# One kernel of a six-part decoder: the products of the Mamba states with C move to GpSimd, the decays to PSUM, and two turns of a loop become one program

**Trace summary.** One profiled execution on the slowest core, in us unless ns is written; L12 is line 12 of the kernel. 1 busy time (PEld: TensorE's weight loads), 2 busy tenths in 40 slices (PEclk: granted clock), 3 DMA queues, 4 the chain that ended last, 5 costly groups with the idle time before them and its releaser, 6 DMA issues. The chain is left out here.

```text
span 1755.9 us, 23022 instructions
## 1 busy us (share of the span) xinstructions
PE 1401.4 (80%) x8604; PEld 876.3 (50%) x8604; DVE 1137.2 (65%) x2287; ACT 790.7 (45%) x1982; POOL 179.8 (10%) x148
## 2 busy tenths in 40 slices
PE   5556659998999879889755665799988988798795
PEld 5222225776666546456531222367765655574573
DVE  5699976113687778367438999731157867773863
ACT  0643205342576256556526332144326744566663
POOL 0000010002000033033010000100020001410410
PEclk9778877999799789979967888689988998899898
DMA  6200000010000000001020000001100000000000
GB/s 277 72 0 1 0 1 24 28 37 9 1 1 1 1 18 20 1 13 25 1 86 0 0 1 0 1 25 37 37 1 1 1 1 7 19 14 6 19 13 13
DMA packets 14230, 35.69 MB, mean 20 GB/s; under 512 B 1569, under 2 KB 6049, under 8 KB 13858
## 3 DMA queue, kind: packets, MB, share of 16 engines
q1 hardware_dynamic: 10274, 27.86, 4.5%
q10 hardware_dynamic: 3840, 6.29, 1.6%
HBM read 22.61 MB, written 5.24 MB: 16 GB/s over the span
## 5 line engine op out<-in xcount | busy, mean ns | idle before, releaser
L642 ACT ACTIVATE scratch<-scratch,a_neg 128x512 f32<-128x512 f32 x128 | 90.6, 720 | 163.6 <-DVE scratch L703 156.0
L581 PE MATMUL psum<-scratch,w_const 128*128 128x512 f32 x256 | 154.6, 738 | 8.1 <-DVE scratch L710 8.1
L895 ACT ACTIVATE scratch<-psum,w_experts 128x512 f32<-128x512 f32 x144 | 98.3, 686 | 136.5 <-PE psum L851 133.0
L575 PE MATMUL psum<-scratch,cb 96*128 96x512 bf16 x128 | 52.8, 445 | 124.2 <-DVE scratch L710 106.5
L703 DVE TENSOR_TENSOR_SCAN scratch<-scratch 128x512 f32<-128x512 f32 x128 | 146.3, 1200 | 0.0
L940 DVE SCALAR_TENSOR_TENSOR y<-psum,comb,y 128x128 f32<-128x128 f32 x128 | 36.0, 344 | 169.4 <-PE psum L875 169.4
L875 PEld LDWEIGHTS psum<-expert_weights,scratch 128*128 128x128 f32 x1152 | 134.3, 192 | 16.7 <-issue 16.3
L851 PE MATMUL psum<-xT,expert_weights 128*128 128x512 f32 x288 | 136.8, 610 | 0.2
L875 PE MATMUL psum<-expert_weights,scratch 128*128 128x128 f32 x1152 | 135.2, 275 | 0.0
L498 POOL TENSOR_SCALAR rstd<-mv 128x4 f32<-128x4 f32 x28 | 6.4, 230 | 1209.7 <-DVE mv L485 1209.7
L1381 ACT ACTIVATE scratch<-psum,mx 128x128 f32<-128x128 f32 x256 | 90.3, 376 | 88.4 <-DVE mx L1472 88.4
(11 more groups left out here) (227 smaller groups left out, 3034.9 us busy)
## 6 DMA issues: line engine op xcount, KB each, us to landing
expert_weights<-in_expert_weights SPq DMA_DIRECT2D x18, 512.0 KB, 3.6
scratch<-scratch ACTq DMA_DIRECT2D x48, 128.0 KB, 2.3
folded_products<-scratch SPq DMA_DIRECT2D x8, 512.0 KB, 2.7
folded<-folded_products SPq DMA_DIRECT2D x8, 512.0 KB, 4.0
w_local<-in_local SPq DMA_DIRECT2D x1, 3122.0 KB
scratch<-in_cross SPq DMA_DIRECT2D x1, 2624.5 KB, 8.9
x<-in_x SPq DMA_DIRECT2D x4, 256.0 KB, 4.2
out<-x SPq DMA_DIRECT2D x4, 256.0 KB, 2.6
```

Of the source, the lines that this page charges most:

```text
L581: ins = pe.matmul(sum_banks[c], ident, t.m.hC[:, 2 * ((n - 1) % 2) + c, :], start=(n == 1), stop=(n == NS))
L642: act.activation(t.m.dA[:, i % 4, :], t.m.delta[:, c, :], ACT.Exp, scale=a_neg[:, c, n:n + 1])\
L895: act.activation(t.m.hid[:, k % 2, f, :], t.a.take(), ACT.Gelu_apprx_tanh, bias=W("experts", "b1")[:, c:c + 1]).then_inc(t.s["a_freed"], 1)
```

**Old kernel.**

- time, median of 3 runs: 1751.31 us (1746.21 to 1763.45)
- time of the profiled execution, and its span: 1757.51 us, 1755.9 us
- PE busy: 1401.4 us (80%)
- DVE busy: 1137.2 us (65%)
- ACT busy: 790.7 us (45%)
- POOL busy: 179.8 us (10%)
- granted TensorE clock, mean: 0.877 of full speed

**Computes.**

```python
def _selective_scan(u, delta, A, Bm, Cm, Dv):
    def step(h, inp):
        d_t, b_t, c_t, u_t = inp
        dA = jnp.exp(d_t[..., None] * A)
        dBu = d_t[..., None] * b_t[:, None, :] * u_t[..., None]
        h = dA * h + dBu
        y_t = jnp.einsum('bdn,bn->bd', h, c_t)
        return (h, y_t)
    ...
x = _layernorm(x + _L0_attn_ref(x, ...))    # Mamba
x = _layernorm(x + _L0_xattn_ref(x, ...))   # cross attention, 16 heads
x = _layernorm(x + _L0_ffn_ref(x, ...))     # a shared expert and 8 routed ones
x = _layernorm(x + _L1_attn_ref(x, ...))    # window attention
x = _layernorm(x + _L1_xattn_ref(x, ...))   # cross attention
x = _layernorm(x + _L1_ffn_ref(x, ...))     # two local-attention layers
```

**Modification.** The product of the states with C is issued by GpSimd instead of VectorE. GpSimd reads C from an SBUF tile of two buffers (Cs), to which ScalarE copies it from PSUM. The decay goes to one PSUM bank of each lane in place of four SBUF tiles; the bank comes from the ring that B and C used, which is left with one bank in this stage. dBu and the states get two buffers each. The loop, its barrier and the clearing in it are gone: each lane runs two rows in one program, with the order tables made anew over both rows (tables not shown; they are about twice as long). All nine experts' weights stay in SBUF and are loaded once; the last layernorm writes to the tile xT, from which the row is stored, while the next row is loaded to x.

```diff
-        ps = [dict(a=bank[i:i + 2], s=bank[i:i + 2], s2=psum[:, i:i + 2], v=bank[i + 2:i + 4], o=bank[i + 3:i + 4]) for i in (0, 4)]
+        ps = [dict(a=bank[i:i + 2], s=bank[i:i + 2], dA=bank[i + 3], s2=psum[:, i:i + 2], v=bank[i + 2:i + 4], o=bank[i + 3:i + 4]) for i in (0, 4)]
...
-        NE = 3
-        we = sb("expert_weights", [P, NE, 2 * FF])
+        we = sb("expert_weights", [P, E + 1, 2 * FF])
...
+            m.out = m.xT[:, :].rearrange("p (t d) -> p t d", t=NT)
...
             m.u, m.zs, m.delta, m.du = (carve(i, NB, T) for _ in range(4))
-            m.dA = carve(i, 4, T)
+            m.hs = carve(i, 2, NB, T)
             early = used[i]
-            m.dBu, m.hs, m.hC = carve(i, 2, T), carve(i, 2, T), carve(i, 4, T)
+            m.dBu0, m.Cs, m.hC = carve(i, 2, T), carve(i, 2, T), carve(i, 4, T)
             m.mid = carve(i, T // 2).bitcast(BF16)
             m.parts = carve(i, T // 2).bitcast(BF16)
+            m.dBu = (m.dBu0, carve(i, 2, T))
...
         def mamba_tensor(t):
             pe = t.eng
             yield
+            if t.row:
+                pe.wait_ge(t.s["v_freed"], t.v.at)
+                pe.wait_ge(t.s["o_freed"], t.o.at)
+            t.v.use(2)
             t.w(t.s["rms_ready"])
...
             sum_banks = [t.a.banks[0], t.a.banks[1]]
+            t.v.use(1)
             for n in range(NS + 1):
                 if n < NS:
                     for which in (n, NS + n):
...
                                   start=True, stop=True).then_inc(t.s["v_filled"], 1)
                 if n >= 1:
                     yield
-                    pe.wait_ge(t.s["v_freed"], t.v.at - (2 if n < NS else 0))
+                    t.w(t.s["state_ready"])
                     for c in range(NB):
                         ins = pe.matmul(sum_banks[c], ident, t.m.hC[:, 2 * ((n - 1) % 2) + c, :],
                                         start=(n == 1), stop=(n == NS))
...
                         ins.then_inc(t.s["states_used"], 1)
...
         def mamba_scalar(t):
             act = t.eng
             yield
+            t.v.use(2)
+            if t.row:
+                act.wait_ge(t.s["stored"], 16 * t.row)
             t.w(t.s["x_loaded"], 16)
...
+            act.wait_ge(t.s["soft_ready"], 2 * t.row + 1)
             act.activation(t.m.delta[:, :, :], t.m.sp1[:, :, :], ACT.Ln, bias=one).then_inc(t.s["soft_ready"], 1)
+            t.skip(v=1)
+            bank_freed = t.v.at
+            t.v.use(1)
             for n in range(NS):
                 for c in range(NB):
                     i = NB * n + c
                     yield
                     if i == 0:
+                        if t.row:
+                            t.w.count(t.s["decay_used"], 1)
+                            t.w.count(t.s["state_ready"], 2)
                         t.w(t.s["delta_ready"])
-                    if i >= 4:
+                        act.wait_ge(t.s["v_freed"], bank_freed)
+                    else:
                         t.w(t.s["decay_used"])
-                    act.activation(t.m.dA[:, i % 4, :], t.m.delta[:, c, :], ACT.Exp, scale=a_neg[:, c, n:n + 1])\
+                    act.activation(t.ps["dA"], t.m.delta[:, c, :], ACT.Exp, scale=a_neg[:, c, n:n + 1])\
                         .then_inc(t.s["decay_ready"], 1)
-            t.skip(v=1 + 2 * NS, o=1)
-            t.v.use(1)
+                t.skip(v=1)
+                yield
+                if n >= 2:
+                    t.w(t.s["state_ready"])
+                act.activation(t.m.Cs[:, n % 2, :], t.v.take(), ACT.Copy).then_inc(t.s["v_freed"], 1)
+            t.skip(o=1)
 
         def mamba_vector(t):
             dve = t.eng
             yield
+            t.v.use(2)
             t.w(t.s["rstd_ready"])
             for i in range(NT):
                 ins = dve.tensor_scalar(t.m.y[:, i, :], t.m.x[:, i, :], t.m.rstd[:, i:i + 1], None, ALU.mult)
...
             yield from t.w.step(dve.tensor_tensor(t.m.delta[:, :, :], t.m.delta[:, :, :], t.m.sp2[:, :, :], ALU.add))
             dve.tensor_tensor(t.m.du[:, :, :], t.m.delta[:, :, :], t.m.u[:, :, :], ALU.mult).then_inc(t.s["delta_ready"], 1)
+            t.v.use(1)
             for n in range(NS):
                 yield
                 if n == 0:
                     t.w(t.s["delta_ready"])
+                    if t.row:
+                        t.w.count(t.s["state_ready"], 2)
+                if n >= 2:
+                    dve.wait_ge(t.s["decay_used"], NB * (NS * t.row + n - 1))
                 bank = t.v.take().rearrange("p (o z) -> p o z", o=1).to_broadcast([P, NB, T])
-                dve.tensor_tensor(t.m.dBu[:, :, :], t.m.du[:, :, :], bank, ALU.mult).then_inc(t.s["v_freed"], 1)
+                dve.tensor_tensor(t.m.dBu[n % 2], t.m.du[:, :, :], bank, ALU.mult).then_inc(t.s["v_freed"], 1)
                 for c in range(NB):
-                    i = NB * n + c
                     yield
                     if c == 0:
                         dve.wait_ge(t.s["v_freed"], t.v.at)
+                        if n >= 2:
+                            t.w(t.s["state_ready"])
                     t.w(t.s["decay_ready"])
-                    dve.tensor_tensor_scan(t.m.hs[:, c, :], t.m.dA[:, i % 4, :], t.m.dBu[:, c, :], 0.0, ALU.mult, ALU.add)\
+                    dve.tensor_tensor_scan(t.m.hs[:, n % 2, c, :], t.ps["dA"], t.m.dBu[n % 2][:, c, :], 0.0, ALU.mult, ALU.add)\
                         .then_inc(t.s["decay_used"], 1)
-                yield
-                bank = t.v.take().rearrange("p (o z) -> p o z", o=1).to_broadcast([P, NB, T])
-                if n >= 2:
-                    t.w(t.s["states_used"])
-                dve.wait_ge(t.s["decay_used"], NB * (n + 1))
-                dve.tensor_tensor(t.m.hC[:, 2 * (n % 2):2 * (n % 2) + 2, :], t.m.hs[:, :, :], bank, ALU.mult)\
-                    .then_inc(t.s["v_freed"], 1)
+                t.skip(v=1)
             yield
             t.w(t.s["sum_filled"], 2)
             for c in range(NB):
...
...
             yield
             t.w(t.s["squares_ready"])
             yield from inverse_root(t, t.m.rstd[:, :], t.m.small[:, 0, 0:NT], ALU.add, EPS, "rstd_ready")
+            t.skip(v=NB + 1)
+            if t.row:
+                t.w.count(t.s["states_used"], 1)
+            for n in range(NS):
+                t.skip(v=2)
+                yield
+                t.w(t.s["decay_used"], NB)
+                t.eng.wait_ge(t.s["v_freed"], t.v.at)
+                if n >= 2:
+                    t.w(t.s["states_used"])
+                C = t.m.Cs[:, n % 2:n % 2 + 1, :].to_broadcast([P, NB, T])
+                t.eng.tensor_tensor(t.m.hC[:, 2 * (n % 2):2 * (n % 2) + 2, :], t.m.hs[:, n % 2], C, ALU.mult)\
+                    .then_inc(t.s["state_ready"], 1)
             yield from norm_pool(t)
-            t.skip(a=6, v=NB + 1 + 2 * NS, o=1)
             t.v.use(1)
+            t.skip(a=6, o=1)
 
 
         def cross_tensor(t, inner, bias):
...
-                        if f == 0:
-                            t.w(t.s[f"expert{k % NE}_loaded"], 16)
-                        pe.matmul(t.a.open(), we[:, k % NE, f * P:(f + 1) * P], t.m.xT[:, :], start=True, stop=True)\
+                        if f == 0 and t.row == 0:
+                            t.w(t.s[f"expert{k}_loaded"], 16)
+                        pe.matmul(t.a.open(), we[:, k, f * P:(f + 1) * P], t.m.xT[:, :], start=True, stop=True)\
                             .then_inc(t.s["a_filled"], 1)
...
-                yield from norm_vector(t, t.m.x, t.m.y, "y_ready")
+                yield from norm_vector(t, t.m.out, t.m.y, "y_ready")
...
-                    batches = (first, second)
-                    tokens = lambda v: v.rearrange("(t p) d -> p t d", p=P)
-                    for b, m, d in zip(batches, rows, sems_of):
-                        sp.dma_start(m.x[:, :, :], tokens(x_in[b])).then_inc(d["x_loaded"], 16)
-                        sp.dma_start(m.folded[:, :], folded_dram[b]).then_inc(d["score_loaded"], 16)
-                    for k in range(E + 1):
-                        if k == NE:
-                            for b, m, d in zip(batches, rows, sems_of):
-                                sp.wait_ge(d["norm_ready"], 3)
-                                sp.dma_start(m.folded[:, :], folded_dram[B + b]).then_inc(d["score_loaded"], 16)
-                        if k >= NE:
-                            for d in sems_of:
-                                sp.wait_ge(d["expert_done"], k - NE + 1)
-                        sp.dma_start(we[:, k % NE, :], experts_in[k]).then_inc(shared[f"expert{k % NE}_loaded"], 16)
-                    for b, m, d in zip(batches, rows, sems_of):
-                        sp.wait_ge(d["y_ready"], 1)
-                        sp.dma_start(tokens(out[b]), m.x[:, :, :]).then_inc(d["stored"], 16)
-                    for d in sems_of:
-                        sp.wait_ge(d["stored"], 16)
...
-            assert all(v == logs[0] for v in logs), logs
-            nc.sync.sem_clear(sems)
```

(153 more changed lines are left out.)

**Outcome.** New time over old: 0.9459, so faster.

The changed kernel takes 1655.71 us (median of 4 runs, 1654.24 to 1675.55) against 1754.15 us of the kernel before, timed beside it; the ratio is 0.9459, 95% interval 0.9385 to 0.9533. The profiled execution took 1675.55 us at a mean granted clock of 0.909 and is the longest of the four; the other three agree within 2.5 us, at 0.919 to 0.921. Its trace is therefore used for stages and instructions, and the medians for the whole.

A forecast was written before the change was run, and what follows sets the result against it. VectorE, busy nearly throughout, was taken to bound both Mamba scan stages. From 1751 us, 77 came off for the product with C, 20 were added for stalls and 18 came off for the border: 1676 us, range 1640 to 1715.

The forecast's parts named there:

- the sum: Whole kernel: 1751 less 77 for the product, plus 20 for stalls, less 18 for the border, giving 1676 us.
- The product with C: Mamba scan stages: 64 instructions of 1201 ns leave VectorE, which bounds them; 76.7 us less over both turns.
- A product takes 2 to 3 us on GpSimd: Scan stages: estimated from a 952 ns memset of the same size; stays under VectorE's 3.6 us per state and lane.
- 20 us are given back: Both scan stages: with one decay bank, a copy of C before an exponential does not fit, stalling scans; 20 us more.
- The border is worth 18 us: Between the turns: one program saves the 900 to 910 us standstill and a little of the ramps; some 18 us less.
- The strongest way to a slower kernel: Scan stages: GpSimd and VectorE serial in SBUF, 6.5 us per state and lane, about 1842 us; slower by over 1% 0.07.

**Why the prediction was right, and which of its terms were off.**

The prediction was 1676 us (1640 to 1715), faster; measured were 1655.71 us, 98 us less than the 1754.15 us beside it where 75 us were forecast. **The main cause is the one it named: the scan stages of the Mamba block are bound by VectorE, and the product of the states with C left VectorE.** With this product alone put back on VectorE the kernel took 1748.79 us, 1.0004 of the time before: without it nothing of the gain is left.

Where the time was saved is not where the sum had it, and that the total came so near is partly luck. The sum put 57 us (77 - 20) into the scan stages and 18 us outside them. In the profiled executions, 82 us apart, the two stages (each from the start of its first scan to that of its last) became 40.5 us shorter (283.1 to 242.6 us) and the rest of the span 41.6 us (1472.8 to 1431.2 us). The new order of the other stages, with the weights loaded once, which the sum left out, made this shift. With the barrier and the whole old Mamba block put back under the new order, the stages took 307.8 us, 25 more than before, and the rest 1430.4 us, 42 less. Under that order, barrier kept, the new Mamba block took 67 us from the stages (307.8 to 240.8 us). What it would have brought in the old order was not tried.

The steps, by ratios to the kernel before (times 1751 us), each against the kernel with the step not yet made (the first three timed with the border still there). By the intervals of the ratios a measured step is known to some 6, 8, 11 and 16 us, from the first to the last:

| step | forecast | measured |
|---|---|---|
| new order of the other stages, weights loaded once, loop written out | not in the sum | -6 us (0.9966; the interval reaches 1.0001) |
| decays in one PSUM bank, B and C in one bank, C copied, two buffers for dBu and the states | +20 us | +13 us (1.0042 against 0.9966) |
| product from VectorE to GpSimd | -77 us | -85 us (0.9556 against 1.0042) |
| border of the turns gone | -18 us | -17 us (0.9459 against 0.9556) |

- *The product with C, 64 instructions of 1201 ns, is on the path, so its 77 us come off.* Right; the 85 us measured do not exclude 77. VectorE's busy time in the two scan stages fell by 71 us when only this was moved; they are less than 77 because one VectorE instruction starts 1.13 us after another of 1.2 us. Another 9 us of waits of VectorE went with it. Put back into the finished kernel the product cost 93 us.
- *A product takes 2 to 3 us on GpSimd, under VectorE's 3.6 us per state and lane.* Right: 2352 ns, 4.66 us for both lanes in a cycle (one state of both lanes) of 6.78 us. The Trainium skill, GPSIMD Engine Reference, section Engine selection, gives GpSimd about twice VectorE's time for a product of two operands; 2352 against 1201 ns agrees.
- *20 us are given back because a copy of C between two exponentials keeps a scan waiting for its decay.* The size was near, the reason wrong. VectorE waited 2.3 us in all for a decay, and a copy took 578 ns, not 720. It waited 11.6 us, in six places, for the spreading of B. One PSUM bank for B and C of a lane lets TensorE write the next B only after C has been copied out; in two of the six places B was written within 0.4 us of the end of such a copy. In the other four, 7.5 us together, the copies had ended 1.7 to 3.2 us before, and TensorE was still at the sums of the products over the states, which stand ahead of B in its order. The longest of these waits, with the sums (L623), the last copy of C (L699), the spreading of B (L617) and VectorE's product with B (L757); start us, us, [idle before and its releaser]:

```profile
936.05 6.44 PE L623 MATMUL psum<-scratch,w_const 128*128 128x512 f32 x8
938.50 0.58 ACT L699 ACTIVATE scratch<-psum 128x512 f32<-128x512 f32 x1
942.32 0.60 PE L617 MATMUL psum<-scratch,cb 96*128 96x512 bf16 x2
943.03 2.35 DVE L757 TENSOR_TENSOR scratch<-scratch,psum 128x1024 f32<-128x1024 f32 x2 [2.96 <-PE psum L617]
```

The granted clock was 0.55 from 936.0 to 942.4 us, against 1.00 from 955.0 to 960.0 us, where VectorE did not wait. With the old Mamba block and its two banks in this order VectorE waited 0.9 us for B, against 12.4 us with the one bank (product on VectorE and barrier in both); which part of the block did that was not tried.

- *The border is worth 18 us.* Near in the times: with the barrier and the clearing put back the kernel took 1671.2 against 1655.7 us, though the intervals of the two ratios overlap. The traces place a third of it: from the start of the last sum of a row's output to the first work on the next, 14.6 us passed before, 11.5 with a barrier in a written-out program, 6.2 after the change. The rest is not placed.
- *The sum left out the new order.* It took 42 us out of the rest of the span (1472.8 us before, 1420 to 1431 us in the six profiles with the new order), but 25 us of that came back as longer scan stages: about half because VectorE does other steps inside them, half because it waits there. Net it is 18 us in the profiles and 6 to 10 us in the times. How these 42 us divide between the order and the weights loaded once was not tried.
- *The strongest way to a slower kernel was that VectorE and GpSimd exclude each other.* The exclusion exists, and the change avoids it. With the decays in an SBUF tile instead of the PSUM bank, and nothing else changed, the kernel took 1716.7 us, 61 us more: scans, then with two SBUF operands, rose from 1206 to 1648 ns. Even so it took 0.979 of the time before, so it would not have been slower. The price named for it, 6.5 us per state and lane, was too high, since GpSimd's product takes 2.35 us and not the 2.9 assumed, and the product with B reads PSUM and is not held up; it was 4.44 us (a cycle of 8.88 us for both lanes).

What stays open: the profiled execution of the changed kernel is 19 to 21 us longer than the other three, so the 5 to 13 us of the product's 85 to 93 us that lie outside the scan stages are not placed.

**What to carry to other kernels.**

Where one engine is busy for the whole of a stage, price a move by the time that the engine is freed for, and look for what the move needs: here a bank, a copy and two buffers cost 13 us and the new order brought 6, so nearly all of the gain in these stages came from the move itself. When GpSimd takes over work that reads SBUF beside VectorE, see that VectorE's instructions of that stage have at most one operand in SBUF; a PSUM bank for the other one was worth 61 us here. A new order that shortens the other stages can lengthen the bound one, so compare whole spans, not one stage.

**What the runs showed of the hardware.**

A VectorE instruction with two SBUF operands and a product of GpSimd that reads SBUF did not run at the same time; whichever came second waited. With the decays in SBUF, scans of two SBUF operands took 1648 ns in the mean beside GpSimd's product, against 1200 in the kernel before, where GpSimd had no work in this stage. The trace of the changed kernel has this too, where the other lane's steps run inside the scans: VectorE's 128x1024 sum of two SBUF tiles (L746), 1.2 us where GpSimd has no product, here takes 2.48 us, and ends 1.1 us after GpSimd's product does. Timelines of GpSimd and of VectorE:

```profile
94.50 2.35 POOL L796 TENSOR_TENSOR scratch<-scratch 128x1024 f32<-128x1024 f32 x1 [43.08 <-DVE scratch L765]
```

```profile
94.34 1.20 DVE L757 TENSOR_TENSOR scratch<-scratch,psum 128x1024 f32<-128x1024 f32 x1
95.45 2.48 DVE L746 TENSOR_TENSOR scratch<-scratch 128x1024 f32<-128x1024 f32 x1
97.86 1.21 DVE L765 TENSOR_TENSOR_SCAN scratch<-psum,scratch 128x512 f32<-128x512 f32 x1
```

The instruction before it, with one operand in PSUM, ran through beside the same product in 1.20 us. The Trainium skill, SBUF — State Buffer, section Who interferes with whom, states that a VectorE instruction with two SBUF inputs contends with a GpSimd instruction that reads SBUF, and one with a single SBUF input, outside the modes that use two ports, does not; both agree with these traces. Writing to PSUM instead of SBUF made the exponential a little shorter: 692 against 720 ns before, and 722 with only the decay put back to SBUF.
